# Two fused pre-norm transformer layers on eight cores: order of loads and V products in the first stage, and fp6 weight rounding spread over the head loop

## What was changed

The q and k weights are asked for when four tiles are normalised instead of two. x tiles 2 and 3 are issued when V's weight has landed. In TensorE's order V's products of tile t - 3 come before the transposes of tile t. Nine more steps of fp6 rounding run ahead of the head loop, which completes three of the eight units; the 35 steps that are left run in the loop, behind the copy of the sums of each block, as 1, 4, 1 and 1 steps in turn. SyncE's unit loads and stores are put between its loads of the mask tables, and the load of the output weight, which takes the rounding's memory, moves from head pair 5 to head pair 6.

```diff
@@ gpsimd_heads
         if layer == 0:
-            g.wait_ge(u_s, 2)
+            g.wait_ge(u_s, 4)
             qk_load(0, 0, own_qk)
             qk_load(1, 1, own_qk)
...
-                    if hp == 5:
+                    if hp == 6:
                         prep.sync_end(g)
                         g.dma_start(out=cm.wo[0][:].rearrange("p (c f) -> p c f", c=NC),
@@ sync_heads
-            for t in range(1, 4):
-                load_x(t)
+            load_x(1)
+            sp.wait_ge(wv_in, 16)
+            load_x(2)
+            load_x(3)
             sp.dma_start(out=dist, in_=cm.dist.ap().broadcast_to([16, NG])).then_inc(dist_in, 16)
...
             prep.sync_units(sp, 0, 2)
             load_emask(sp, 1)
-            prep.sync_units(sp, 2, len(prep.units))
+            prep.sync_units(sp, 2, 3)
             for hp in range(2, NHP):
+                prep.sync_units(sp, hp + 1, hp + 2)
                 load_emask(sp, hp)
@@ vector_heads
                 if t >= 12:
                     advance(units, 3)
-            for _ in units:
-                pass
+            advance(units, 9)
...
                 if s == 4 and b:
                     sums_copy(b - 1)
+                    advance(units, (1, 4, 1, 1)[(b - 1) % 4])
@@ tensor_heads
             for t in range(NT + 3):
+                if t >= 3:
+                    v_project(t - 3)
                 if t < NT:
                     transposes(t)
-                if t >= 3:
-                    v_project(t - 3)
```

## The program it belongs to

```python
x = L0_attn_x                                    # (8, 2048, 1024) float32
x = x + L0_attn(layernorm(x), ...)               # softmax(q k^T / 8 * decay mask) v, 16 heads
x = x + L0_ffn(layernorm(x), weight, bias)       # x and weight rounded to fp6 in blocks of 32
x = x + L1_attn(layernorm(x), ...)               # plain attention, residual, layer norm
x = x + L1_ffn(layernorm(x), w_gate, w_up, w_down)   # fp4 in blocks of 16, silu(gate) * up
# in L0_attn
q, k, v = x @ Wq.T + bq, x @ Wk.T + bk, x @ Wv.T + bv
scores = (q @ k.T) / sqrt(64) * decay_mask       # decay_mask = sum_n mix_n * dp_n ** |i - j|
# in L0_ffn, weight
scales = max(max(abs(blocks)) / 7.5, eps)
wd = nearest_fp6(blocks / scales) * scales
```

## The kernel as it stood

| | before |
|---|---|
| median time of 3 runs (lowest, highest) | 2259.47 us (2257.97, 2260.64) |
| the profiled execution: time, span | 2255.53 us, 2254.0 us |
| PE busy | 2011.7 us (89%) |
| DVE busy | 1780.6 us (79%) |
| ACT busy | 1495.2 us (66%) |
| POOL busy | 793.2 us (35%) |
| mean granted TensorE clock of the eight cores | 0.96 to 0.964 |

### Its profile

How to read it: one execution, slowest core, us unless ns; L and a number is a source line. 1 busy time by engine, 2 the same in 40 slices (tenths; PEclk the granted TensorE clock), 3 DMA queues, 4 the chain that set the end, 5 groups by cost and what they waited for, 6 DMA issues and landing times. The chain is left out here.

```text
span 2254.0 us, 44233 instructions; the slowest of 8 cores (2236.0 to 2254.0 us)
## 1 busy us (share of the span) xinstructions
PE 2011.7 (89%) x13384; PEld 854.0 (38%) x13472; DVE 1780.6 (79%) x2563; ACT 1495.2 (66%) x1858; POOL 793.2 (35%) x614
## 2 busy tenths in 40 slices
PE   4959999999996799899999999998748999999998
PEld 2424444444432344433233333323323444444444
DVE  4678888888885788488888989863666888888886
ACT  4448888888895465489899999996543343343332
POOL 0165566666561334023322323221222222222221
PEclk9979999999998999999999999999978999999999
DMA  8521011122052322134346433334662001101100
GB/s 174 165 58 28 11 38 38 28 41 45 19 58 60 90 94 79 61 88 103 85 109 134 121 113 94 113 85 140 215 195 36 29 20 39 38 20 39 39 20 29
DMA packets 120611, 168.33 MB, mean 75 GB/s; under 512 B 71824, under 2 KB 75920, under 8 KB 120256
## 3 DMA queue, kind: packets, MB, share of 16 engines
q1 hardware_dynamic: 82912, 148.72, 22.2%
q0 software_dynamic: 37472, 16.78, 6.6%
HBM read 130.74 MB, written 43.65 MB: 77 GB/s over the span
## 5 line engine op out<-in xcount | busy, mean ns | idle before, releaser
L839 ACT ACTIVATE a_ebf<-a_psS 128x1024 bf16<-128x1024 f32 x512 | 502.8, 1029 | 30.5 <-PE a_psS L924 13.6
L934 PE MATMUL a_pA<-a_ebf,c_v_all 128*64 128x512 bf16 x1024 | 397.3, 388 | 0.3 <-ACT a_ebf L839 0.3
L935 PE MATMUL a_pA<-a_ebf,c_v_all 128*64 128x512 bf16 x1024 | 397.5, 388 | 0.0
L939 PE MATMUL a_pB<-a_ebf,c_ones 128*64 128x512 bf16 x1024 | 390.0, 381 | 4.4 <-DVE a_lsum L681 3.8
L940 PE MATMUL a_pB<-a_ebf,c_ones 128*64 128x512 bf16 x1024 | 390.2, 381 | 0.0
L713 DVE TENSOR_TENSOR a_msk<-a_psS,a_emask 128x1024 f32<-128x1024 f32 x256 | 311.8, 1218 | 79.6 <-ACT a_ebf L833 37.1
L923 PE MATMUL a_psS<-a_qb,a_kb 64*128 64x512 bf16 x768 | 296.1, 386 | 59.5 <-DVE a_msk L713 26.2
L880 PE MATMUL a_pj<-c_u_fm,c_wqk 128*64 128x512 bf16 x960 | 322.2, 393 | 11.8 <-DVE a_kb L694 7.6
L882 PE MATMUL a_pj<-c_u_fm,c_wqk 128*64 128x512 bf16 x960 | 322.5, 394 | 0.0
L836 ACT ACTIVATE a_ebf<-a_psS 128x1024 bf16<-128x1024 f32 x256 | 262.2, 1024 | 66.7 <-PE a_psS L918 65.1
L294 POOL TENSOR_TENSOR p_wqb<-p_q,p_scale 128x1024 bf16<-128x1024 bf16 (+1 forms) x76 | 152.8, 2026 | 418.9 <-DVE p_q L285 418.9
(11 more groups left out here) (172 smaller groups left out, 3955.8 us busy)
## 6 DMA issues: line engine op xcount, KB each, us to landing
xs<-r_xt SPq DMA_DIRECT2D x30, 512.0 KB, 3.7
r_xt<-xs SPq DMA_DIRECT2D x30, 512.0 KB, 3.9
p_wch<-f_wd SPq DMA_DIRECT2D x32, 352.0 KB, 4.2
p_wch<-f_wg SPq DMA_DIRECT2D x22, 512.0 KB, 5.8
p_wch<-f_wu SPq DMA_DIRECT2D x22, 512.0 KB, 5.5
r_xt<-x SPq DMA_DIRECT2D x16, 512.0 KB, 4.0
y<-r_xt SPq DMA_DIRECT2D x16, 512.0 KB, 2.9
a_emask<-a_gtab SPq DMA_DIRECT2D x16, 480.0 KB, 4.5
```

What stands on the lines that cost most here:

```text
L839: s.activation(out=ebf[g % NE][:], in_=psS[g % 2][:], func=AF.Exp, scale=np.float32(0.125)).then_inc(ex, 1)
L934: pe.matmul(pA[b % 2][0:64, :], v_all[:, vb:vb + 64], e[:, 0:512], start=first, stop=last, tile_position=(0, 0))
L935: pe.matmul(pA[b % 2][64:128, :], v_all[:, vb + 64:vb + 128], e[:, 512:1024], start=first, stop=last, tile_position=(0, 64))
L939: pe.matmul(pB[0:64, :], ones[:, 0:64], e[:, 0:512], start=first, stop=last, tile_position=(0, 0))
```

## Expected

It took the kernel to be bound first by arrivals, then by VectorE's order of work. Terms 23 + 2.5 + 3 - 3 = 25.5 us, from 2259.5 to 2234 us, between 2227 and 2245.

## Timing with the edit

The kernel needs nearly the same time, 0.43% more.

| | before | after |
|---|---|---|
| median time of 6 runs each | 2258.51 us | 2268.26 us |
| ratio after / before, 95% interval | | 1.0043 [1.003, 1.0057] |
| the profiled execution: time, span | 2255.53 us, 2254.0 us | 2267.41 us, 2265.9 us |
| first masked score starts, median of the 8 cores | 134.9 us | 145.4 us |
| last masked score starts, median of the 8 cores | 701.4 us | 712.8 us |

Some runs, one of the six after (2428.01 us) among them, were longer with the cores of one die at a lower granted clock; the medians of this table include them, the ratio and the times given for the experiments do not. The last two rows are medians worked out from the traces of the profiled executions. The kernel was forecast at 2234 us and became about 10 us slower.

The account below looks back on a forecast made before the run.

Parts of the forecast that it names:

- The step that failed: First stage: after V's products start 3 us earlier, TensorE is busy until the projections and keeps the lead.
- The slow case: Head loop: holes not spare, 20 insertions each delay TensorE 1.64 us, 33 in all, first stage gains nothing; 2267 us; slower 0.03.
- The rounding spread: Ahead of the head loop: only three fp6 units stay in VectorE's queue, freeing about 23 us on the path.
- The loop: Head loop: 35 steps over 20 blocks mostly fit VectorE's 1.22 us hole, 3 us charged; about 2.5 us return from TensorE's clock.
- The held loads: First stage: V's weight lands some microseconds earlier, so V's products start 3 us earlier, estimated between 0 and 6.
- 23 us from the wait: Before the first masked score: TensorE's wait for VectorE's rounding of all eight units goes, about 23 us gained.
- 2.5 from the clock: After the wait: TensorE was granted 0.74 of its clock over 10 us; without the idle stretch about 2.5 us return.
- the 3 us for V's stage: First stage: gain of 3 us from V's products starting earlier, since they need only three tiles transposed and normalised.

## Afterwards

### Why the prediction was wrong

**The outcome and its cause.** The kernel became 0.43% slower (2258.51 to 2268.26 us) because TensorE now runs V's products of tile t - 3 ahead of the transposes of tile t, while ScalarE still copies u of tile t (the transposed tile) ahead of V of tile t - 4 (the result of products). That closes a ring through two queues that are worked off in order, so that a tile of the first stage takes 6.24 us instead of 3.90 us in most turns. TensorE waited twelve times, 26.2 us in all, for V copies, and three of the twelve turns ran partly at the lower clock level and took another 1.7 us each. The end of the opening projections moved from 114.5 to 147.5 us, more than what the spread rounding had opened. With this order alone in the old kernel the time was 2271.1 us. With the whole change kept and ScalarE's two copies swapped as well, it was 2235.9 us.

**The step that failed.** The prediction moved the start of V's products by 3 us and then said: "After that TensorE is busy until the projections, and keeps the lead." It took the pace of the old order, 3.90 us a tile, and priced the exchange only by what it does to the first product. It never wrote down which releases the new order makes late. TensorE's next products need the V copy of two tiles before; that copy stands behind a u copy; that u copy needs the transposes that had just been moved behind a group of products. Each turn then holds 3.45 us of products, 0.6 of transposes, and two copies of 1.02 us that nothing of TensorE covers. The slow case that it named did not price this either: it charged 33 us for rounding steps in the loop and came to 2267 us. The measured time is near that number by luck, as those steps cost 2.4 us.

The Trainium skill, "TensorE: Matmul & The Clock Gate", under "Architectural detail: the array is 16× 32×32, not 1× 128×128", says that ScalarE's and VectorE's queues are strictly first in, first out. The trace agrees: V copies whose input was ready started only when the u copy ahead of them had waited up to 5.51 us for its transposes and run.

**The rounding spread: right.** The forecast was that taking five of the eight fp6 units out of VectorE's queue ahead of the head loop frees about 23 us. With that part alone the first mask came 21.6 us earlier and the kernel took 2234.05 us, 22.3 us under the runs beside it. In the whole change the wait was gone too, but the late projections had taken its place: the first mask stood 0.3 us behind the start of the last projection copy.

**The loop: right in both terms.** The rounding steps were to fit the hole of 1.22 us that VectorE had behind its copy of the sums, with 3 us to pay, and about 2.5 us were to come back from TensorE's clock, which had been low behind the wait. With the rounding spread alone, the stretch from the first to the ninth mask, in which no new step stands yet, took 17.18 us instead of 20.04 us (medians of the cores): 2.9 us came back. From the ninth mask to the last it took 548.85 us instead of 546.49 us: 2.4 us were paid. In the whole change 2.3 us were paid, but only 1.2 us came back, as the first of these stretches took 18.86 us. It took about 17.2 or about 18.8 us on the single cores of the runs with the rounding spread; what decides between the two is open. The average price of a long step was off in both directions: one of the two took 1.22 us, within the hole, and the other 1.90 us, where the forecast had 1.64 and 1.61.

**The held loads: wrong in sign.** Holding x tiles 2 and 3 and the q and k weights back was to start V's products 3 us earlier. V's weight did land earlier, 20.2 to 20.8 us after its issue instead of 24.6 to 27.1. But tiles 2 and 3 were now asked for only then: tile 2's statistics started at 25 to 27 us instead of 15 to 17 us. With the old order of TensorE the first product was 3.5 us later with the held loads than without (35.2 against 31.7 us); with the new order, and ScalarE's turned, it was at 32.2 us, where with TensorE's new order alone, without the held loads, it stood at 27.1 us. In time, the kernel with all of the change but TensorE's order took 2240.05 and 2242.23 us, against 2234.05 us with the rounding spread alone. The prediction noted that tile 3 would land after the weight, but said that products need only three tiles (0 to 2) normalised and transposed. In VectorE's order the statistics of tile 3 come ahead of normalising tile 2, so the first product waits for tile 3 to land: in the changed kernel these statistics started at 29.80 us, the normalising of tile 2 at 31.36, its transposes at 32.43 and the first product at 33.23. That chain was left out.

On transfers side by side, the Trainium skill, "DMA: Bandwidth & Descriptors", under "Issuing engines are not separate DMA queues", says that transfers share the same 16 DMA engines and interleave, whichever engine starts them. The traces agree as far as they go: V's weight, asked for by GpSimd, landed some 5 us sooner when SyncE's two x tiles and GpSimd's q and k weights were held back, and the two tiles landed some 9 us later. Which of the two held parts helped the weight was not tested.

**The sum.** Forecast: 23 us from the wait, 2.5 from the clock and 3 from an earlier start of V's products, less 3 for the loop, 25.5 us gained. With the rounding spread alone the traces show 21.6 + 2.9 - 2.4 = 22.1 us, and the time fell by 22.3 us. So the failed term is the 3 us for V's stage. From the spread rounding alone to the whole change is a loss of 32 us, since the whole change is 9.75 us slower than the kernel before. Swapping the two copies of ScalarE on top of the whole change brought nearly all of it back (2235.9 us).

### What to carry to other kernels

Before an engine's order is changed, write for one steady turn who releases whom, with every engine's queue in its own order, and close the loop: here the turn took the 6.24 us of the ring, and not the 4.06 us for which TensorE, its busiest engine, worked. Where two engines hand work to each other in both directions, look whether an exchange on one side wants the matching exchange on the other; here the kernel took 2268.3 us with one swap and 2235.9 us with both. When loads are held back so that another lands sooner, add the whole chain behind the held ones to the moment they are asked for.

### What the runs showed of the hardware

- With gaps of 2.2 us in each turn of 6.24 us, and TensorE busy in the rest, its granted clock fell at times: 0.71 over 78.21 to 84.00 us and 0.70 over 98.62 to 104.40 us, 1.00 over the groups behind each of them. A group of 16 products took 5.30 instead of 3.61 us there. In the kernel before, with the same products 3.90 us apart in most turns and no such gaps, the granted clock was 1.00 from 40 to 60 us and from 60 to 80 us.
- With the rounding spread over the head loop, VectorE's multiply into fp8 took 1.22 us on each of five occasions, and the multiply out of fp8 1.87 to 2.00 us. Between 70 and 140 us in the kernel before, each took either 1.22 to 1.23 us or about 2.0 us, the longer times only while GpSimd multiplied. GpSimd multiplied beside the steps of 1.22 us in the loop too (for 1.16 us of the one at 173.38 us), so a busy GpSimd alone does not decide the price. What does was not tested.
